# Selective scans on one core: the sum over states gathered token-major in PSUM by transposes

### Which function is being tuned?

```python
xv, z = split(layer_norm(x) @ in_w); z = silu(z)
xc = silu(conv3x3(xv) + conv_b)                     # 384 channels, L = 1024
xs = [xc, xc transposed in h,w, both reversed]      # 4 directions
dts, Bs, Cs = split(xproj(xs))                      # 12, 16, 16 rows
delta = softplus(dt_w @ dts + dt_b)                 # (4, 384, L)
for t: h = exp(delta_t * A) * h + (delta_t * x_t) * B_t;  y_t = sum over n of h * C_t
y = y + Ds * xs;  y = the four directions summed, back in the order of the image
x = x + (layer_norm(y) * z) @ out_w
x = x + gelu(layer_norm(x) @ w1 + b1) @ w2 + b2
# closing block: the same scan on 192 channels of x itself, + Ds * xs, summed, layer_norm
```

### What does the change do?

The sum over states is held in PSUM with tokens on the partitions. Each hc is brought in by eight accumulating transposes of 128 tokens in place of the identity matmuls, and the first parked sum of a later block comes back by identity matmuls as before. The parked sum, yT, is token-major; halfway through the directions each tile of it is turned to the other order of the image ("turn", new side work of TensorE and ScalarE). D times x enters the last sum of each tile by eight matmuls with a diagonal matrix dsd. ScalarE copies the last sums, and the norm reads yT in SBUF; the 24 transposes and VectorE's D times x are gone. TensorE sums two steps later in its own order (BEHIND = 2), ScalarE copies a sum one step later, the buffer sp_l is replaced by delta and du, and the plan of the side work has other steps.

```diff
+BEHIND = 2
...
-        LAST = ((("delta", 2), ((31, 0), (32, 1), (33, 2), (34, 3), (35, 4), (39, 5))),
-                (("next rows",), ((35, 0), (36, 1), (37, 2), (38, 3), (39, 4))))
-        PLAN_3 = planned((("delta", 0), ((9, 0), (10, 1), (11, 2), (12, 3), (13, 4), (17, 5))),
-                         (("delta", 1), ((20, 0), (21, 1), (22, 2), (23, 3), (24, 4), (28, 5))), *LAST)
-        FIRST_3 = planned((("delta", 1), ((24, 0), (25, 1), (26, 2, 3), (27, 4), (31, 5))), *LAST)
-        PLAN_2 = planned((("rows",), ((6, 0, 1), (7, 3, 4))),
-                         (("delta", 0), ((8, 0, 1), (9, 2, 3), (11, 4), (15, 5))),
-                         (("delta", 1), ((16, 0, 1), (17, 2, 3), (19, 4), (23, 5))))
+        def chain(b, *later):
+            return (b, 0), (b + 1, 1), (b + 2, 2, 3, 4), (b + 3, 5)
+
+        LAST = ((("delta", 2), chain(30)),
+                (("next rows",), ((41, 0), (42, 1), (43, 2), (44, 3), (45, 4))))
+        PLAN_3 = planned((("delta", 0), chain(8)), (("delta", 1), chain(19)), *LAST)
+        FIRST_3 = planned((("delta", 1), ((24, 0, 1), (25, 2, 3, 4), (26, 5))), *LAST)
+        TURN_3 = planned((("turn", 0), ((13, 0), (14, 1))), (("turn", 1), ((23, 0), (24, 1))),
+                         (("turn", 2), ((34, 0), (35, 1))))
+        PLAN_2 = planned((("rows",), ((1, 0), (2, 1), (3, 3), (4, 4))), (("delta", 0), ((8, 0, 1), (9, 2, 3, 4), (10, 5))),
+                         (("delta", 1), ((16, 0, 1), (17, 2, 3, 4), (18, 5))))
+        TURN_2 = planned((("turn", 0), ((13, 0, 1),)), (("turn", 1), ((21, 0, 1),)))
...
-        def scans(T, rows, delta_of, step, evac, ahead=0):
-
-
-
-            do = {"rows": rows, "delta": delta_of}
+        def at_start(T, rows, delta_of):
+
+
             for stage in [*range(T), 3, 4]:
                 rows(0, stage)
             for stage in range(6):
                 delta_of(0, 0, stage)
+
+        def scans(T, step, ahead=0, after=lambda s: None, **do):
+
+
             steps = K * NS * T
             for s in range(ahead):
                 for what, *args in side_work(T, s):
                     do[what](*args)
             for s in range(steps):
-                g, n = s // NB, s % NB
-                if ahead and s + ahead < steps:
+                step(s)
+                if s + ahead < steps:
                     for what, *args in side_work(T, s + ahead):
                         do[what](*args)
-                step(g, g // (NH * T), g // T % NH, g % T, n)
-                if not ahead:
-                    for what, *args in side_work(T, s):
-                        do[what](*args)
-                if n == 1 and g:
-                    h = g - 1
-                    evac(h, h // (NH * T), h // T % NH, h % T)
-            evac(g, K - 1, NH - 1, T - 1)
+                after(s)
+
...
-                        e.tensor_tensor(out=d, in0=sp_l[0:P, :], in1=sp_e[0:P, :], op=ALU.subtract)\
+                        e.tensor_tensor(out=d, in0=d, in1=sp_e[0:P, :], op=ALU.subtract)\
                             .then_inc(delta_done.sem, 1)
...
-                        e.activation(sp_l[0:P, :], sp_s[0:P, :], ACT.Ln).then_inc(ln_done.sem, 1)
-
-                def step(g, k, nh, tile, n):
-                    s = g * NB + n
+                        if k >= 1:
+                            e.wait_ge(mul1_done.sem, I.at(mul1_done, last))
+                        e.activation(du[0:P, tile, :], sp_s[0:P, :], ACT.Ln).then_inc(ln_done.sem, 1)
+                def turn(k, tile, stage):
+
+                    if stage == 1:
+                        e.wait_ge(st_full.sem, I.at(st_full, I.unit[("turn", tile)] + 1))
+                        e.activation(yT[0:P, :, 128 * tile:128 * tile + 128].rearrange("p c (q w) -> p c q w", w=WW),
+                                     bank2(ST, P).rearrange("p (w c q) -> p c q w", w=WW, c=TOK), ACT.Copy)\
+                            .then_inc(turn_done.sem, 1)
+
+                def evac(g):
+                    _, k, nh, tile, _ = place(T, g * NB)
+                    to = yT[:, :, 128 * tile:128 * tile + P]
+                    if I.closing and (k, nh) == (K - 1, NH - 1):
+                        to = x_next[:, :, P * tile:P * tile + P]
+                    e.wait_ge(summed.sem, I.at(summed, (g + 1) * NB))
+                    e.activation(to, bank2(Y).rearrange("p (c d) -> p c d", c=TOK)[:, :, 0:P], ACT.Copy)\
+                        .then_inc(y_evac.sem, 1)
+
+                def step(s):
+                    g, k, nh, tile, n = place(T, s)
                     if n == 0 and nh == 0:
                         e.wait_ge(delta_done.sem, I.at(delta_done, k * T + tile + 1))
                     col = (tile * K + DIRS[k]) * NS + nh * NB + n
-                    e.wait_ge(mul2_done.sem, I.at(mul2_done, s - 1))
-                    e.activation(bank2(2 * (s % 2), P), delta[0:P, tile, :], ACT.Exp,
-                                 scale=A[0:P, col:col + 1]).then_inc(exp_done.sem, 1)
-
-                def evac(g, k, nh, tile):
-                    if (k, nh) != (K - 1, NH - 1):
-                        e.wait_ge(summed.sem, I.at(summed, (g + 1) * NB))
-                        e.activation(ysb[0:P, tile, :], bank2(Y, P), ACT.Copy).then_inc(y_evac.sem, 1)
-
-                scans(T, rows, delta_of, step, evac)
+                    if s >= 2:
+                        e.wait_ge(mul2_done.sem, I.at(mul2_done, s - 1))
+                    to = bank2(2 * (s % 2), P)
+                    e.activation(to, delta[0:P, tile, :], ACT.Exp, scale=A[0:P, col:col + 1]).then_inc(exp_done.sem, 1)
+                    if n == 2 and g:
+                        evac(g - 1)
...
+                for t in range(T):
+                    ins = e.tensor_scalar(dsd[0:P, t, 0:P], ident[0:P, 0:P], ds_sum[0:P, t:t + 1], None, ALU.mult)
+                ins.then_inc(dsd_made.sem, 1)
...
-                        e.scalar_tensor_tensor(out=sp_l[0:P, :], in0=sp_l[0:P, :], scalar=ln_one[0:P, 0:1],
+                        e.scalar_tensor_tensor(out=d, in0=du[0:P, tile, :], scalar=ln_one[0:P, 0:1],
                                                in1=d, op0=ALU.subtract, op1=ALU.add).then_inc(sum_done.sem, 1)
...
-                def evac(g, k, nh, tile):
-                    if (k, nh) == (K - 1, NH - 1):
-
-                        e.wait_ge(summed.sem, I.at(summed, (g + 1) * NB))
-                        e.scalar_tensor_tensor(out=ysb[0:P, tile, :], in0=xc[0:P, tile, :],
-                                               scalar=ds_sum[0:P, tile:tile + 1], in1=bank2(Y, P),
-                                               op0=ALU.mult, op1=ALU.add).then_inc(y_final.sem, 1)
...
-                norm(I, 0, lambda j: ps[:, j, 0:DI], lambda j: yn[:, j, :], turned, range(2, 2 + TOK))
+                norm(I, 0, lambda j: yT[:, j, :], lambda j: yn[:, j, :], y_evac, [G0] * TOK)
...
+                def turn(k, tile, stage):
+                    if stage == 0:
+                        st_taken(("turn", tile))
+                        e.wait_ge(y_evac.sem, I.at(y_evac, (k * NH - 1) * T + tile + 1))
+                        for c in range(TOK):
+                            ins = e.transpose(ps[0:P, ST + c // 4, 128 * (c % 4):128 * (c % 4) + 128],
+                                              yT[:, c, 128 * tile:128 * tile + P], ident[:, :])
+                        ins.then_inc(st_full.sem, 1)
+
+                def sum_up(s):
+
+                    if s < 0:
                         return
-                    who, count_ = I.free[("delta", k, tile)]
-                    e.wait_ge(who.sem, I.at(who, count_))
-                    for half in range(2):
-                        ins = e.matmul(ps[0:P, ST + half, :], wdt[:, DIRS[k], tile * P:tile * P + P],
-                                       dts[:, HALF * half:HALF * half + HALF], start=True, stop=True)
-                    ins.then_inc(st_full.sem, 1)
-
-                def step(g, k, nh, tile, n):
-                    s = g * NB + n
-                    first_block = (k, nh) == (0, 0)
-                    if n == 0:
-                        who, count_ = y_taken(I, g)
-                        e.wait_ge(who.sem, I.at(who, count_))
-                        if not first_block:
-                            turn = (k, nh) == (K // 2, 0)
-                            kept = ysb[0:P, tile, :].rearrange("p (a b) -> p b a" if turn else "p (a b) -> p a b", a=HH)
-                            for half in range(2):
-                                e.matmul(ps[0:P, Y + half, :].rearrange("p (a b) -> p a b", a=16), ident[0:P, 0:P],
-                                         kept[:, 16 * half:16 * half + 16, :], start=True, stop=False)
+                    g, k, nh, tile, n = place(T, s)
+                    fresh = n == 0 and (k, nh) == (0, 0)
+
+                    def turned_in(src, fresh, stop):
+                        for c in range(TOK):
```

(157 more changed lines are left out.)

65 lines of the change are left out of this document (30 added, 35 removed).

### What did one profiled run look like?

How to read it: one execution, slowest core, us unless ns; L and a number is a source line. 1 busy time by engine, 2 the same in 40 slices (tenths; PEclk the granted TensorE clock), 3 DMA queues, 4 the chain that set the end, 5 groups by cost and what they waited for, 6 DMA issues and landing times.

```text
span 33721.1 us, 202115 instructions
## 1 busy us (share of the span) xinstructions
PE 22771.8 (68%) x48880; PEld 8702.5 (26%) x48880; DVE 29445.4 (87%) x20391; ACT 12928.8 (38%) x12014; POOL 19838.4 (59%) x8397
## 2 busy tenths in 40 slices
PE   6666666666666666666666666666666666666777
PEld 2222222222222222222222222222222222222222
DVE  8888888888888888888888888998888888888889
ACT  3333333333333333333333333333333333333333
POOL 6655555555555555555555556666655555555566
PEclk9999999999999999999999999999999999999877
DMA  2222222222222222222222222222222222222233
GB/s 94 85 88 88 84 86 88 84 85 88 79 88 86 84 88 84 85 88 79 87 85 84 88 82 85 85 88 88 85 91 88 79 87 87 83 88 85 90 95 94
DMA packets 908570, 2915.36 MB, mean 86 GB/s; under 512 B 90145, under 2 KB 248346, under 8 KB 897734
## 3 DMA queue, kind: packets, MB, share of 16 engines
q1 hardware_dynamic: 906998, 2898.61, 26.2%
HBM read 2760.89 MB, written 140.51 MB: 86 GB/s over the span
## 4 chain that ended last, share of the span: by engine, by line
DVE 51%; issue 24%; PE 17%; POOL 3%; DMA 2%; ACT 2%; DVEq 1%; SPq 1%; POOLq 0%; ACTq 0%
DVE ps L689 42%; PE ps L820 5%; DVE sp_e L677 3%; PE ps L858 2%; PE ps L864 2%; DVE hc L695 2%; POOL db L452 2%; DVE sp_l L681 2%; PE ps L791 1%; PE ps L774 1%; PE ps L802 1%; PE ps L845 1%; PE ps L816 1%; DMA bc<-rows_parked 1%; POOL du L442 1%
## 5 line engine op out<-in xcount | busy, mean ns | idle before, releaser
L452 POOL TENSOR_TENSOR db<-du,bc 128x1024 f32<-128x1024 f32 (+1 forms) x7424 | 17442.1, 2356 | 6375.9 <-DVE ps L689 6318.7
L820 PE MATMUL ps<-hc,ident 128*128 128x512 f32 (+1 forms) x29696 | 15431.3, 651 | 7573.7 <-DVE hc L695 7510.0
L689 DVE TENSOR_TENSOR_SCAN ps<-ps,db 128x1024 f32<-128x1024 f32 (+1 forms) x7424 | 16971.0, 2286 | 371.8 <-POOL db L452 336.1
L569 ACT ACTIVATE ps<-delta,A 128x1024 f32<-128x1024 f32 (+1 forms) x7424 | 8296.9, 1118 | 15285.7 <-DVE hc L695 15125.6
L820 PEld LDWEIGHTS ps<-hc,ident 128*128 128x128 f32 (+1 forms) x29696 | 5447.8, 200 | 17658.8 <-DVE hc L695 12410.0
L695 DVE TENSOR_TENSOR hc<-ps,bc 128x1024 f32<-128x1024 f32 (+1 forms) x7424 | 9085.3, 1224 | 258.4
L437 POOL TENSOR_TENSOR delta<-sp_l,sp_e 128x1024 f32<-128x1024 f32 (+1 forms) x464 | 1087.3, 2343 | 3925.1 <-DVE sp_l L681 3925.1
L816 PE MATMUL ps<-ysb,ident 128*128 128x512 f32 (+1 forms) x3248 | 1976.3, 736 | 1371.7 <-ACT ysb L575 905.9
L430 POOL MEMSET bc<- 128x3468 f32 x36 | 107.6, 2989 | 3510.6 <-PE ps L866 3510.4
L677 DVE SCALAR_TENSOR_TENSOR sp_e<-sp_s,sp_e 128x1024 f32<-128x1024 f32 (+1 forms) x464 | 1081.3, 2330 | 800.7 <-ACT sp_s L557 800.7
L791 PE MATMUL ps<-xc,wxp 128*44 128x512 f32 (+1 forms) x1856 | 1270.5, 821 | 695.9 <-ACT xc L517 687.5
(11 more groups left out here) (70 smaller groups left out, 8846.5 us busy)
## 6 DMA issues: line engine op xcount, KB each, us to landing
bc<-rows_parked SPq DMA_DIRECT2D x4608, 512.0 KB, 4.8
bc<-rows_parked SPq DMA_DIRECT2D x512, 384.0 KB, 4.0
z_parked<-bc SPq DMA_DIRECT2D x36, 1536.0 KB, 5.1
bc<-z_parked SPq DMA_DIRECT2D x36, 1536.0 KB, 8.1
x_between<-bc SPq DMA_DIRECT2D x72, 768.0 KB, 5.7
bc<-x_between SPq DMA_DIRECT2D x40, 768.0 KB, 4.8
x_next<-x_between SPq DMA_DIRECT2D x36, 768.0 KB, 4.8
rows_parked<-bcr SPq DMA_DIRECT2D x160, 128.0 KB, 3.6
```

Source lines behind the costliest of these rows:

```text
L452: e.tensor_tensor(out=db[0:P, s % SLOTS, :], in0=du[0:P, tile, :], in1=bc[0:P, 0, n, :], op=ALU.mult).then_inc(mul1_done.sem, 1)
L569: e.activation(bank2(2 * (s % 2), P), delta[0:P, tile, :], ACT.Exp, scale=A[0:P, col:col + 1]).then_inc(exp_done.sem, 1)
L689: e.tensor_tensor_scan(backward(a, k), backward(a, k), backward(b_, k), 0.0, ALU.mult, ALU.add).then_inc(scan_done.sem, 1)
L820: ins = e.matmul(ps[0:P, Y + half, :], ident[0:P, 0:P], hc[0:P, s % SLOTS, HALF * half:HALF * half + HALF], start=first_block and n == 0, ...
```

### How fast was the old version?

| What | Value |
|---|---|
| Profiled execution, its own time | 33722.94 us |
| Span of its trace | 33721.1 us |
| VectorE (DVE) busy | 29445.4 us, 87% |
| TensorE matmuls (PE) busy | 22771.8 us, 68% |
| GpSimd (POOL) busy | 19838.4 us, 59% |
| ScalarE (ACT) busy | 12928.8 us, 38% |
| Scan L689 | x7424, mean 2286 ns |
| Product hc L695 | x7424, mean 1224 ns |
| GpSimd db L452 | x7424, mean 2356 ns |
| GpSimd delta L437 and du L442 | x464 each, mean 2343 and 2607 ns |
| VectorE L677 | x464, mean 2330 ns; 1.22 us at 7972.38 us, the first of its image |
| VectorE D times x, L702 | x116, median 1270 ns |
| TensorE clock granted, whole execution | 0.912 of full speed |

### What was predicted before the run?

VectorE was taken to set the time inside the scans, busy for 99.03 of 100 us. The terms summed as 33,715 + 1,150 - 95 - 40 + 50 = 34,780 us, 80% range 34,450 to 34,980 us.

### Faster or slower?

Change in run time: +5.2%.

The changed kernel takes 35,459.14 us (median of four runs) against 33,713.65 us for the kernel before in the same comparison: a ratio of 1.0517, 95% interval 1.0504 to 1.053, or 1,745 us more. The profiled execution has a span of 35,455.2 us.

What follows compares the result with a forecast made beforehand.

Steps and rivals of the forecast that it cites:

- the stall: In the scans: with one db made ahead, VectorE waits 3.85 us for the next, 424 times.
- the offset: In the scans: VectorE's first delta instruction takes 1.22 instead of 2.35 us beside an idle GpSimd, leaving 2.7 us net.
- The step that failed: In the scans: only what VectorE does or waits for counts, one scan and one product taking 3.46 us.
- the end of an image: After the scans: D times x leaves VectorE, two of three tiles pure gain, about 95 us over the program.
- the last tile's: D times x of the third tile gives way to eight diagonal matmuls and a 1.02 us ScalarE copy, about even.
- a lower clock: Stages after the scans: if transposes let TensorE's clock sink, a few us lost per image, put at 50 us.
- The norm that reads SBUF: After the scans: the norm reads SBUF instead of PSUM, some 1 us less per image, about 40 us.
- the transposes: In the scans on TensorE: eight in about 0.9 us against 1.98 us of matmuls per step, off the path.
- The prediction's rival: GpSimd keeps its lead, no stall arises, only savings remain: about 33,600 us; faster by over 0.2% was given 0.07.

### Why the prediction missed: the stall was right, a second cost was not seen

**The main cause.** The kernel became 1,745 us slower chiefly because the new plan puts GpSimd's two delta instructions one step after VectorE's two, where they had been four steps after, so that only one product delta * x * B (db) is ready when VectorE has finished. With the pair alone put back to four steps the kernel took 34,279.1 us instead of 35,459.14 us: 1,180 us of the loss. The kernel before with that one change took 34,970.31 us instead of 33,711.34 us. The second cause is in how the semaphores count: with the scan's semaphore alone put back to start at 4, the kernel took 34,850.38 us, 609 us less, and the kernel before with it at 0 took 34,292.41 instead of 33,708.62 us. With both put back it took 33,681.16 us against 33,711.34 us for the kernel before, a ratio of 0.9991 with an interval of 0.9981 to 1.0. So the rest of the change, the transposes in the sum and D times x moved off VectorE, is neutral or at best 0.1% to the good.

**Right: the stall and its size.** The prediction added up GpSimd's pair and the next product, 7.3 us, took off the 3.46 us of a step, and expected 3.85 us per delta, 424 times. The trace shows 424 stalls of 3.75 to 4.34 us, 4.02 us in the mean, and the wait for GpSimd grew from 336.1 to 2,024.5 us: 1,688 us / 424 = 3.98 us each, as some short waits of before are gone.

**Right: the offset.** VectorE's first delta instruction, of two, was forecast to fall from 2.35 to 1.22 us, as GpSimd stands idle beside it. Its mean fell from 2,330 to 1,217 ns, 517 us less. The net of the two was forecast at 1,150 us and measured at 1,180 us. The Trainium skill, SBUF — State Buffer, section "Who interferes with whom", says that a VectorE instruction with two SBUF inputs and a GpSimd instruction that reads SBUF exclude each other, the later one waiting for the earlier; the trace agrees, as this instruction reads two SBUF buffers and takes 1.22 us beside an idle GpSimd and in the kernel before 2.35 us when a product db began about 1.1 us ahead of it.

**The step that failed: that the sum named all that VectorE does or waits for.** The prediction took a step, one scan and one product, to stay at 3.46 us wherever db was ready, and its sum has no term for this. It is 3.53 to 3.56 us in the changed kernel: 0.07 to 0.10 us more in nearly every one of 7,424 steps, 635 us of idle time before the product. In the kernel's text this is only a few semaphores that start at 0 in place of 1, 2 or 4, and some lines that raised them gone. By it the register instruction at the product moves ahead of the scan, and a separate wait instruction of 21 ns appears between the two. That instruction starts only when the scan has ended, and the product starts 0.09 us after the scan's end in place of 0.02 us (read in the kernel before with the scan's semaphore alone changed, and without that edit). With that semaphore alone put back in the changed kernel the time fell by 609 us and the idle time before the product from 893.5 to 257.7 us. Added to the forecast, 34,780 + 609 = 35,389 us, 70 us short of the time. The Trainium skill, Perfetto Trace Analysis, section "Identifying Dependency Chains", says that an instruction that waits on several engines can get EventSemaphore instructions ahead of it; the trace agrees, with 7,424 of them at the wait for the scan in the slower form and an ALU instruction in their place in the faster one.

**Off in size: the end of an image.** The prediction took off 95 us for D times x, held the last tile's to be about even, and put a lower clock at 50 us in the stages after the scans. TensorE's granted clock did sink, from 0.912 to 0.648 over the program. No run shows the 50 us: VectorE's four large waits in those stages come to 2,452 us (1,457.1 + 184.2 + 215.8 + 594.6) where they were 2,461 us (1,449.7 + 189.2 + 223.8 + 598.1). At the end of an image, where 14 us from 8,236 us on show a clock of 0.62, between the lower level of 1.2 GHz (0.50) and the full 2.4 GHz, the eight transposes and 16 diagonal matmul instructions take 5.3 us and VectorE waits 6.41 us for the copy behind them; before, it waited 2.08 and 0.64 us around its own 1.28 us. The waits there are 243 us in all (219.7 + 23.6) against 116 us (90.1 + 25.7). That takes back most of the 148 us that VectorE's D times x cost, and leaves about 20 us. The stretch in the changed kernel:

```profile
8237.99 1.97 PE L842 MATMUL ps<-ident,hc 128*128 128x128 f32 x8 [1.56 <-DVE hc L721]
8239.75 3.50 PE L864 MATMUL ps<-dsd,xc 128*128 128x128 f32 x16
8244.34 3.78 DVE L646 BATCH_NORM_STATS2 st<-yT 128x6 f32<-128x384 f32 x8 [6.41 <-ACT yT L586]
```

The norm that reads SBUF came out at about 60 us (184.6 us for its 320 instructions before; the same ones take 115.4 + 9.6 us now), where 40 were forecast.

**Off in size: the transposes.** They were put at 0.9 us per step. They take 1.97 us at the low clock (granted 0.50, 1.2 GHz) and 1.09 us at the high one (1.00, 2.4 GHz); the identity matmuls had taken 1.98 us in stretches at 0.97. The conclusion, that inside the scans they are off the path, stood, since a step leaves 3.46 us: with both causes put back VectorE is as busy as before, 99.1% of a stretch of 300 us.

The prediction's rival was that GpSimd keeps its lead and only the savings remain, about 33,600 us. With GpSimd's lead alone put back the kernel took 34,279.1 us; only with the semaphore put back too did it take 33,681.16 us.

### What carries over to other kernels?

When a side job passes through two engines inside a pipeline of slots, check how much stock the second engine has when its part begins. Placed as many steps behind the first's as there are slots, here four, it found all of them full; at one step behind it was stopped with one product in stock, and the bottleneck engine waited 3.98 us more each time, 2.8 us net of the shorter delta instruction. Distances of two and three steps were not tried. Read a diff's changes to semaphores' starting values as changes to the instruction stream of the bottleneck engine: 0.08 us between two instructions is nothing once and 600 us in 7,424 steps. And when an engine's idle time grows with no releaser named in the trace, look at what its sequencer executes in the gap.

### What did the runs show of the hardware that was not expected?

- A wait instruction of 21 ns at the scan's semaphore, between a scan and the product that needs it, lengthens a step by about 0.08 us: 3.53 to 3.56 us against 3.46 us where the product itself waits for the scan. It does so with and without the transposes. In the chain of one step without them the wait instruction starts about 0.02 us after the scan's end, takes 0.02 us, and 0.04 us more pass before the product starts. A wait instruction whose semaphore has long been raised costs nothing: in the kernel before, 7,344 of the same 21 ns stand ahead of the scan, and from the start of a product to the start of the next scan it is 1.14 us with them and 1.15 us in the kernel in which a register instruction stands there in their place.
- Eight transposes per step leave the granted clock at a mean of 0.60 to 0.67 in the scans, where four matmul instructions of 512 columns had kept 0.97. The trace shows both levels: eight transposes take 1.97 us where 0.50 is granted (1.2 GHz, 8,150 to 8,155 us) and 1.09 us where 1.00 is (2.4 GHz, 8,191 to 8,194 us). Nothing in the scans became slower through it; the stages with dense matmuls kept their times (L900, the changed kernel's up-projection, has a mean of 649 ns, and 646 ns before).
- With the pair put back, the second delta instruction of VectorE has a mean of 1,452 ns, in the kernel before 1,273 ns and in the changed kernel 1,279 ns, about 80 us in all. The trace of the kernel with both put back shows where: 40 of the 464, one in each image, take 3.35 us and the others 1.27 us, and 40 x 2.08 = 83 us. At one of the 40 (8,868.58 us) GpSimd is making four products db in a row from 8,860.61 to 8,870.85 us, so the instruction, which reads two SBUF buffers, starts beside a GpSimd instruction, as the first one does elsewhere.
